# Macaron block on one core: expert numbers packed, set-up work moved, one sum moved to VectorE

**Profiler page.** The page is one execution under the profiler, slowest core; times in us unless marked ns, Lnnn a source line. Parts: engine busy times, 40 slices in busy tenths (PEclk is TensorE's granted clock), DMA queues, the critical chain, the costliest instruction groups (busy, mean ns, idle before and its releaser), DMA issues.

```text
span 2012.0 us, 44565 instructions
## 1 busy us (share of the span) xinstructions
PE 1623.8 (81%) x13288; PEld 1220.2 (61%) x13288; DVE 1300.5 (65%) x3477; ACT 1112.2 (55%) x2787; POOL 1146.2 (57%) x1798
## 2 busy tenths in 40 slices
PE   3354588899935989898999999999998729999994
PEld 3354587888833555555555555655554428888884
DVE  6755266777733766777677777777767336777774
ACT  2332255566622666666666666666665415666663
POOL 4766288877753434455444455444453335777776
PEclk9999999999967999999999999999999859999997
DMA  5231111111108766755656764756660120111110
GB/s 187 77 116 67 55 44 55 54 58 58 49 28 142 107 104 102 116 99 104 107 97 106 128 103 102 115 93 107 110 110 31 60 75 25 61 56 59 58 56 21
DMA packets 146497, 166.14 MB, mean 83 GB/s; under 512 B 16310, under 2 KB 136668, under 8 KB 146270
## 3 DMA queue, kind: packets, MB, share of 16 engines
q1 hardware_dynamic: 132046, 126.75, 32.9%
q0 software_dynamic: 13440, 35.72, 5.7%
q10 hardware_dynamic: 784, 0.81, 0.1%
HBM read 100.75 MB, written 63.25 MB: 82 GB/s over the span
## 4 chain that ended last, share of the span: by engine, by line
PE 55%; DVE 11%; issue 10%; POOL 9%; ACT 8%; DMA 4%; DVEq 2%; SPq 1%; POOLq 0%; ACTq 0%
PE bank L1367 18%; PE bank L1527 8%; PE bank L1511 6%; PE bank L1491 5%; PE bank L1555 4%; ACT space L904 4%; DVE bm L1266 3%; PE bank L1374 3%; PE bank L1359 2%; PE bank L1452 2%; PE bank L1493 2%; DVEq L402 1%; PE bank L1440 1%; POOL rs L710 1%; POOL sorted L595 1%
## 5 line engine op out<-in xcount | busy, mean ns | idle before, releaser
L1266 DVE TENSOR_REDUCE bm<-bank 128x4 f32<-128x512 f32 x640 | 435.3, 687 | 241.2 <-PE bank L1493 239.3
L904 ACT ACTIVATE space<-bank 128x512 f32<-128x512 f32 x640 | 369.8, 595 | 308.4 <-PE bank L1527 197.2
L746 POOL TENSOR_SCALAR_AFFINE_SELECT space<-space 128x256 f32<-128x256 f32 x512 | 199.7, 408 | 441.5 <-ACT space L904 440.7
L852 ACT ACTIVATE space<-bank 128x256 bf16<-128x256 f32 x560 | 207.2, 375 | 197.8 <-PE bank L1440 175.9
L1491 PE MATMUL bank<-ks,qsa 96*128 96x512 bf16 (+3 forms) x1024 | 277.2, 310 | 48.8 <-DVE bm L1266 30.5
L1511 PE MATMUL bank<-qsa,ks 99*128 99x512 bf16 (+3 forms) x1024 | 247.6, 303 | 57.6 <-ACT space L904 50.6
L1367 PE MATMUL bank<-w_h,xtO_l 128*128 x1120 | 252.2, 308 | 47.3 <-issue 25.9
L1367 PEld LDWEIGHTS bank<-w_h,xtO_l 128*128 128x128 f32 x1120 | 199.1, 196 | 61.7 <-issue 61.7
L1491 PEld LDWEIGHTS bank<-ks,qsa 96*128 96x128 bf16 x1024 | 100.7, 98 | 201.8 <-DVE bm L1266 120.5
L1226 DVE SCALAR_TENSOR_TENSOR space<-bank,rs,qsa 128x256 f32<-128x256 f32 x280 | 116.4, 477 | 156.5 <-issue 96.3
L1493 PE MATMUL bank<-mask_q,identb 128*128 128x128 bf16 x1024 | 195.8, 223 | 0.0
(11 more groups left out here) (252 smaller groups left out, 4422.0 us busy)
## 6 DMA issues: line engine op xcount, KB each, us to landing
scratch<-chunks SPq DMA_DIRECT2D x64, 384.0 KB, 2.5
qsa<-scratch SPq DMA_DIRECT2D x192, 128.0 KB, 4.7
ks<-scratch SPq DMA_DIRECT2D x192, 128.0 KB, 8.2
qsa<-sorted SPq DMA_DIRECT2D x140, 132.0 KB, 2.1
x<-out_dram SPq DMA_DIRECT2D x16, 512.0 KB, 5.4
res<-out_dram SPq DMA_DIRECT2D x16, 512.0 KB, 10.4
x<-in_L_attn_x_dram SPq DMA_DIRECT2D x6, 512.0 KB, 4.1
res<-in_L_attn_x_dram SPq DMA_DIRECT2D x5, 512.0 KB, 4.0
```

Of the source, the lines that this page charges most:

```text
L746: ins = eng.affine_select(out=v, in_=v, compare_op=ALU.is_ge, fill=0.0, base=0, pattern=[[0, 2], [1, P]], channel_multiplier=-1)
L852: ins = eng.activation(junk[:, (4 if done == "z" else 0) + 2 * b + m, :], halves(src(b))[:, m, :], ACT.Square, accum_out=dst[:, 2 * b + m: ...
L904: eng.activation(dst, v, ACT.Exp, scale=SCALE).then_inc(sem["exp_ready"], 1)
L1266: eng.tensor_reduce(dst, src, AX.X, ALU.max).then_inc(sem["block_maxima"], 1)
```

**Old kernel.**

| what | value |
|---|---|
| median of three runs | 2007.51 us (2003.43 to 2016.69) |
| profiled execution | 2013.68 us, span 2012.0 us |
| busy TensorE / VectorE / ScalarE / GpSimd | 1623.8 / 1300.5 / 1112.2 / 1146.2 us |
| granted TensorE clock, share of full speed, whole span | 0.955 |
| 400 to 500 us (stage A): TensorE, VectorE, ScalarE, GpSimd busy | 95.23, 72.91, 62.95, 79.76 us; clock 1.00 |
| 1600 to 1800 us (stage B): the same | 152.81, 118.36, 93.10, 119.37 us; clock 0.86 |
| low part of wqkv on GpSimd (L652, one instruction) | 3.512 us |

**Computes.**

```python
# x: 16 x 512 x 256, fp32
x = x + 0.5 * ffn(layernorm(x))
x = x + attention(layernorm(x))          # causal, 16 heads of 16
x = x + 0.5 * ffn(layernorm(x))

def ffn(x):                              # 4 experts, 256 -> 256 -> 256
    scores = xf @ gate_W + gate_b        # xf: 8192 tokens x 256
    top, idx = top_k(scores, 2); weights = softmax(top)
    expert e: LN(relu(LN(xf @ W1[e] + b1[e]) * g1[e] + be1[e]) @ W2[e] + b2[e]) * g2[e] + be2[e]
    return sum over the two chosen experts of weight * expert(xf) + xf
```

**Modification.** The two expert numbers of the two blocks of a unit are packed in one integer in base 4, so that an engine loads one word for each unit and takes the four numbers out with shifts and masks. VectorE loads it one step earlier, behind the scaling of the second products. The first of the two sums goes from GpSimd to VectorE, ahead of the normalising. The low parts of the attention weights are cut into four pieces, one for each of steps 4 to 7, still on GpSimd; the key tiles are set by ScalarE, in steps 10 to 17.

```diff
--- before.py
+++ after.py
@@ -86,7 +86,7 @@
         hot = {k: [sb(f"hot{k}{m}", [P, T + 1, NPAIR], bf16) for m in range(2)] for k in "AB"}
         run = {k: [sb(f"run{k}{m}", [P, NPAIR]) for m in range(2)] for k in "AB"}
         place = {k: [sb(f"place{k}{m}", [P, T], i32) for m in range(2)] for k in "AB"}
-        table = {k: sb(f"table{k}", [P, 2, NBLK], i32) for k in "AB"}
+        table = {k: sb(f"table{k}", [P, NU], i32) for k in "AB"}
         start = {k: sb(f"start{k}", [P, NBLK], i32) for k in "AB"}
         fill_at = {k: sb(f"fill_at{k}", [P, NPAIR], i32) for k in "AB"}
         rt_pos = sb("rt_pos", [P, T, NPAIR])
@@ -233,7 +233,7 @@
             mk(f"x_low_{k}", C)
         NCHAIN = 21
         NPOS = 4
-        NTABLE = 17
+        NTABLE = 18
         for k in "AB":
             mk(f"row_std_{k}", 1)
             mk(f"row_facts_{k}", 3)
@@ -399,8 +399,8 @@
 
         def experts(eng, k, s):
 
-            return [[eng.value_load(table[k][0:1, m, 2 * s + b:2 * s + b + 1], min_val=0, max_val=NEXP - 1)
-                     for m in range(2)] for b in range(2)]
+            v = eng.value_load(table[k][0:1, s:s + 1], min_val=0, max_val=NEXP ** 4 - 1)
+            return [[eng.snap((v >> 2 * (2 * b + m)) & (NEXP - 1)) for m in range(2)] for b in range(2)]
 
 
         def a0_x(i, c):
@@ -674,15 +674,14 @@
 
             def before_attention(s):
 
-                if s == 4:
-                    low_weights(wqkv, st_qkv, 3)
-                if s == 5:
-                    low_weights(wo, st_wo, 4)
-                if s == 6:
-                    eng.wait_ge(sem["pool_weights"], 4)
-                if 6 <= s < 14:
-                    m, h = (s - 6) // 4, 4 * ((s - 6) % 4)
-                    eng.memset(ks[m][:, h:h + 4, :], 1.0).then_inc(sem["keys_set"], 1)
+                if 4 <= s < 8:
+                    a = (s - 4) * 512
+                    w_, st = (wqkv, st_qkv) if s < 7 else (wo, st_wo)
+                    high, low = [v[:, :, :].rearrange("p c n -> p (c n)") for v in w_]
+                    a = a if s < 7 else 0
+                    eng.wait_ge(sem["act_setup"], 3 if s < 7 else 4)
+                    eng.tensor_tensor(low[:, a:a + 512], st[:, a:a + 512], high[:, a:a + 512].bitcast(fp32),
+                                      ALU.subtract).then_inc(sem["pool_weights"], 1)
 
             def ffn(k, s):
                 n = FIRST[k] + s
@@ -695,10 +694,8 @@
                     eng.tensor_tensor(rs1[n % 2][:, :], va1[n % 2][:, :], neghalf[:, 0:4], ALU.pow).then_inc(sem["y_rstd"], 1)
                 if 0 <= s - 3 < NU:
                     m = n - 3
+                    v = u[m % 2].rearrange("p (b k) n -> p b k n", b=2)
                     eng.wait_ge(sem["z_scaled"], at("z_scaled", m))
-                    eng.wait_ge(sem["shifted"], at("shifted", m))
-                    v = u[m % 2].rearrange("p (b k) n -> p b k n", b=2)
-                    eng.tensor_tensor(acc[m % 2], acc[m % 2], v[:, :, 0, :], ALU.add).then_inc(sem["sum_first"], 1)
                     eng.wait_ge(sem["sum_first"], at("sum_first", m))
                     eng.tensor_tensor(acc[m % 2], acc[m % 2], v[:, :, 1, :], ALU.add).then_inc(sem["summed"], 1)
                 if 0 <= s - 2 < NU:
@@ -885,6 +882,12 @@
             turn_high(0)
             for s in range(NU + 2):
                 ffn("A", s)
+                if 10 <= s < 18:
+                    m, h = (s - 10) // 4, 4 * ((s - 10) % 4)
+                    if s == 10:
+                        eng.wait_ge(sem["pool_weights"], 6)
+                    eng.activation(ks[m][:, h:h + 4, :].rearrange("p h (t s) -> p (h t) s", s=P),
+                                   ones[:, :].unsqueeze(1).broadcast_to([P, 4 * T, P]), ACT.Copy).then_inc(sem["keys_set"], 1)
 
             def exp_part(i, p, j):
                 k, kp = keys_at(i, p)
@@ -1157,8 +1160,14 @@
                     done(12 + 2 * m)
                     eng.tensor_reduce(rt_e[:, m, :], rt_part, AX.X, ALU.add).then_inc(sem[name], 1)
                     done(13 + 2 * m)
-                eng.tensor_copy(table[k][:, 0, :], rt_e[:, 0, :]).then_inc(sem[name], 1)
-                eng.tensor_scalar(table[k][:, 1, :], rt_e[:, 1, :], float(PAIRS[0][1]), None,
+                two = rt_e[:, 2, :].rearrange("p (s b) -> p s b", b=2)
+                eng.scalar_tensor_tensor(out=rt_e[:, 2, :], in0=rt_e[:, 1, :], scalar=float(NEXP), in1=rt_e[:, 0, :],
+                                         op0=ALU.mult, op1=ALU.add).then_inc(sem[name], 1)
+                done(16)
+                eng.scalar_tensor_tensor(out=rt_e[:, 0, 0:NU], in0=two[:, :, 1], scalar=float(NEXP ** 2), in1=two[:, :, 0],
+                                         op0=ALU.mult, op1=ALU.add).then_inc(sem[name], 1)
+                done(17)
+                eng.tensor_scalar(table[k][:, :], rt_e[:, 0, 0:NU], float(PAIRS[0][1] * (NEXP + NEXP ** 3)), None,
                                   ALU.add).then_inc(sem[name], 1)
 
             step(eng.memset(st_b, 0.0))
@@ -1213,12 +1222,20 @@
                                 scalar=zf[m % 2][:, 2 * b + j:2 * b + j + 1], in1=g2b[:, bass.ds(held[m][b][j], 1), :],
                                 op0=ALU.mult, op1=ALU.mult)
                         ins.then_inc(sem["z_scaled"], 1)
+                if s == 0:
+                    eng.wait_ge(sem[f"table_step_{k}"], at(f"table_step_{k}", 0))
+                    held[n] = experts(eng, k, s)
+                if s + 1 < NU:
+                    held[n + 1] = experts(eng, k, s + 1)
                 if s + 1 < NU:
                     turn_low(n + 1)
+                if 0 <= s - 3 < NU:
+                    m = n - 3
+                    v = u[m % 2].rearrange("p (b k) n -> p b k n", b=2)
+                    eng.wait_ge(sem["shifted"], at("shifted", m))
+                    eng.wait_ge(sem["z_scaled"], at("z_scaled", m))
+                    eng.tensor_tensor(acc[m % 2], acc[m % 2], v[:, :, 0, :], ALU.add).then_inc(sem["sum_first"], 1)
                 if s < NU:
-                    if s == 0:
-                        eng.wait_ge(sem[f"table_step_{k}"], at(f"table_step_{k}", 0))
-                    held[n] = experts(eng, k, s)
                     eng.wait_ge(sem["y_rstd"], at("y_rstd", n))
                     eng.wait_ge(sem["y_turned"], at("y_turned", n - 1))
                     for b in range(2):
```

**Effect.** Change in run time: -1.3%.

The changed kernel takes 1984.7 us (median of three runs, 1984.36 to 1985.0), against 2007.51 us. These medians stand to each other as 0.9886; the ratio on record, with which those of the experiments are to be compared, is 0.9874, with a 95% interval of 0.9842 to 0.9905. The profiled execution has a span of 1982.6 us at a granted TensorE clock of 0.952, against 2012.0 us at 0.955.

A forecast was written before the change was run, and what follows sets the result against it. The prediction took TensorE to bound ordinary units of both expert stages, and GpSimd those with key fills. Gains of 25, 8 and 3 us, less 3 us for the clock, made 33 us off 2007.5: 1974 us, range 1957 to 1995.

The forecast's parts named there:

- TensorE sets an ordinary unit, at 9.34 us with a gap of about 0.47 us for the register reads, and the gap goes: Both expert stages: TensorE bounds units without key fills; one load with shifts hides its gap, 9.34 to about 8.9 us.
- the strongest way to the other side: TensorE's sequencer: shifts and masks cost nearly the three loads, the 0.47 us gap stays; about 1996 us; within 1%: 0.15.
- Each ordinary unit then takes about 8.9 us, 25 us for 58 of them: Both expert stages: about 58 units without key fills each gain 0.43 us through TensorE's closed gap, 25 us in all.
- 3 us less gain, for units of the second stage at a lower TensorE clock: Second expert stage: 3 us taken off the gain for units in which the TensorE clock is down anyway.
- VectorE takes on about 0.69 us and loses most of 2.10: VectorE, ahead of the normalising: adds a 128x512 sum, about 0.69 us, loses most of 2.10 us issue, stays below TensorE.
- GpSimd loses a sum: GpSimd in the expert stages: loses one sum and the key fill, which took 1.82 us of a 10.55 us unit.
- Eight fill units from 10.55 to about 9.6 us, 8 us, and the low weights 3 us: First stage: eight key-setting units gain 0.95 us each as ScalarE takes the fills, 8 us; low weights in four, 3 us.

**Why the prediction was right in direction and range, and too high in the gain.**

The forecast was 1974 us, 33 us less than before, with a range of 1957 to 1995. The measured time is 1984.7 us, 22.8 us less; by the ratio on record, 0.9874 (0.9842 to 0.9905), about 25 us. The main cause of the gain is that each engine reads one packed word for a unit of two blocks and not four expert numbers, with the set-up work leaving GpSimd as the second. Put back alone in the changed kernel, the four reads raise the ratio to 0.9942 (0.9919 to 0.9964), so they are worth about 0.7%, or 14 us; the set-up alone, in the kernel before, gave 0.9956, about 9 us (it was not put back in the changed kernel). Both together, with the sum left on GpSimd, gave 0.9866, the whole of it.

- *TensorE sets an ordinary unit, at 9.34 us with a gap of about 0.47 us for the register reads, and the gap goes.* Right for the unit that it was read from, and the gap went. Idle for "issue" ahead of the first weight products' loads fell from 61.7 to 10.2 us over the kernel. The shifts and masks did not cost what the loads had, which was the strongest way to the other side. But TensorE did not run without a wait for data in every ordinary unit. In the very next one, at 451 to 454 us of the kernel before, the chain of waits went through VectorE's own four register reads, and these were 4.7% of the chain of the second stage. The packing took away both, and how much of the gain belongs to which engine stays open.
- *Each ordinary unit then takes about 8.9 us, 25 us for 58 of them.* This is the term that was too large, and its mechanism was wrong: the ordinary unit of the changed kernel is mostly not set by TensorE. Without the two short units at its start, the second stage went from (312.43 - 14.44) / 32 = 9.31 to (303.70 - 13.53) / 32 = 9.07 us a unit, 0.24 us less and not 0.43. What held the units was in the trace before and was not weighed: ScalarE may write a base row only when the store of two units before has landed, and then squares, factor and the next store follow one another in a loop. Before, that wait was 0.48 to 0.66 us a unit around 440 us and 30.7 us in 31 waits over the second stage, and the landings were 2.1% of the chain of waits there; in the changed kernel it was 58.6 us in 31 waits, and they were 19.3%. One turn of the loop was 8.38 us with a landing of 2.14 us, 8.87 with one of 2.41 and 9.96 with one of 3.73. So it was luck that the median unit of the second stage, 8.84 us, came out at the forecast 8.9: it is the loop with a common landing. TensorE's own time went lower, to 8.57 us, as the first weight product behind the gap had also been 0.26 us slower (0.97 against 0.71 us). With a third accumulator tile and nothing else changed, the wait was gone, 8.57 us was the most common unit (the mean of the second stage was 8.77) and the two stages took 14.0 and 9.6 us less (ratio to the kernel before 0.9701, 0.9643 to 0.976).
- *3 us less gain, for units of the second stage at a lower TensorE clock.* There was next to nothing to take off. The granted clock in the kernel before was 0.97 from 1660 to 1700 us, where these units begin, and 1.00 from 1700 to 1800 us; the low values lay ahead of them, 0.56 from 1600 to 1660 us, and made the mean of 1600 to 1800 us 0.86. Without this term the forecast would have been 3 us further off.
- *VectorE takes on about 0.69 us and loses most of 2.10.* Right: the sum is 0.68 us and no "issue" is left ahead of the normalising. With the sum alone moved, and the reads still four, the kernel was not slower either (0.997, 0.9946 to 0.9994), as the reads ran beside the sum.
- *GpSimd loses a sum.* It does, and in the changed kernel this brought nothing that the runs can tell from zero: with the sum put back the ratio was 0.9866 (0.9818 to 0.9914). The room was spent on waiting for the loop. The sum counts on GpSimd only where GpSimd is full, as in the fill units before, and at 8.75 us a unit it would be the next bound once the loop is gone; that was not tried.
- *Eight fill units from 10.55 to about 9.6 us, 8 us, and the low weights 3 us.* Right in size: the set-up moved alone shortened the first stage by 9.9 us against 11. ScalarE's fill is 1.92 us, as estimated.

The DMA landings that set the loop were 2.0 to 4.4 us in the kernel before, with a median of 2.5, over those of its 140 stores whose landing the trace tells. The Trainium skill, page "DMA: Bandwidth & Descriptors", section "Anatomy of one DMA — SWDGE (gpsimd) path", puts a fixed part of about 2.0 us on each transfer issued by GpSimd, most of it the receipt of the write from the target memory. The least landing, 2.0 us, agrees with that; why single ones take 3.7 us was not tried and stays open.

**What to carry to other kernels.**

When one engine's gap closes, look for the loop that was hidden just beneath it: a buffer of two tiles that is stored by DMA closes a loop of landing, refill, work and store, if the engines' programs put these steps behind one another. Its length is read from the chain of waits with the long landings too, not with the median alone. Here a wait of half a microsecond on such a store, in an engine off the bound, was the sign that the next step would land there. A third buffer broke the loop; issuing the store ahead of the next factor was not tried. Room made on an engine was worth time here only in the stretches where that engine was full; ask it stage by stage, and test it by putting the work back.

**What the runs showed of the hardware.**

- A register read from SBUF cost VectorE about 0.5 us (pieces of 0.19 and 0.30 us in the chain of waits around 1850 us of the kernel before), four of them 2.1 us; on TensorE four showed as 0.47 us only. With one read and shifts and masks, TensorE's weight loads behind the reads sat idle for "issue" 10.2 us in all, where it had been 61.7.
- The first weight products behind a gap of 0.49 us took 0.97 us for six, those behind none 0.71 us (the latter with the third accumulator tile), both at a granted clock of 1.00 in their stretches.
- The cost of putting a 0.68 us instruction on an engine that reads registers was close to zero when it ran beside the reads: 2.10 us of idle became 1.51.
- Landings of the same indirect store, 128 rows of 1 KB, spread from 2.0 to 4.4 us in one execution of the kernel before.
